# Local attention with a ternary FFN on eight cores: other load and mask orders at the start, projections moved within one step, the last tile in three banks

## The diff under test

- Start: the second half of `wk` is loaded after five of the eight loads of `wft` and not before them. The sum of the absolute values and the scale come before the first mask; key jobs, masks and ternary pairs are in another order.
- Steps 0 and 1: the last two ternary pairs stand apart in step 0 (one after the first mask, one after the first product with the values). The normalisation of step 0 and the statistics and `rstd` behind it go to step 1.
- A step with no output tile that has projections and isn't its block's last (step 21 alone) makes them between its two products with the values.
- Last tile: it accumulates in the three banks of `p_p`, in pieces of 512, 256 and 256 columns, each added and stored by itself. The first half of its `f_proj` goes before the first product with the values.

```diff
@@ -30,6 +30,7 @@
 AR = 2 * KW
 ROWS = NL * KW
 NEG = -1.0e30
+LAST = ((0, 512), (512, 256), (768, 256))
 
 
 def nwin(b):
@@ -443,41 +444,41 @@
                     AF.Copy, scale=wab[:, 13:14]), ("att", i, hf))
                 done += m
 
-        def p_out(t):
-
-            return p_s if t == NO - 1 else p_f
-
-        def f_proj(t):
+        def pieces(t):
+
+
+            if t < NO - 1:
+                return [(512 * k, 512, p_f[:, 512 * k:512 * k + 512]) for k in range(2)]
+            return [(col, n, p_p[:, 512 * k:512 * k + n]) for k, (col, n) in enumerate(LAST)]
+
+        def f_proj(t, ks=range(8)):
             b = out_block(t)
-            acc = p_out(t)
             q.need("tensor", "wft", *[("xnt", b, r) for r in (t, t + 1)])
             if t == NO - 1:
-                q.need("tensor", ("sadd", NW - 1, 1))
+                q.need("tensor", *[("pev", jobs[0] - k) for k in range(1, NP + 1)])
             elif t >= 1:
                 q.need("tensor", ("out", t - 1))
-            for k in range(8):
-                for jh in range(2):
-                    q.do("tensor", lambda e, k=k, jh=jh: e.matmul(
-                        acc[:, 512 * jh:512 * jh + 512], rows_of(b, k, KW * t + 3, KW),
-                        w_b["wft"][:, k * H + 512 * jh:k * H + 512 * jh + 512],
-                        start=(k == 0), stop=False), ("f", t) if (k == 7 and jh == 1) else None)
+            for k in ks:
+                for col, n, acc in pieces(t):
+                    q.do("tensor", lambda e, k=k, col=col, n=n, acc=acc: e.matmul(
+                        acc, rows_of(b, k, KW * t + 3, KW),
+                        w_b["wft"][:, k * H + col:k * H + col + n],
+                        start=(k == 0), stop=False), ("f", t) if (k == 7 and col + n == H) else None)
 
         def o_proj(t):
             i = out_step(t)
-            acc = p_out(t)
             q.need("tensor", *weight("wo", 0), *weight("wo", 1), ("att", i, 0))
-            order = [(k, jh) for k in range(8) for jh in range(2)]
+            order = [(k, p) for k in range(8) for p in pieces(t)]
             if t == NO - 1:
-                order = [(k, jh) for kh in range(2) for jh in range(2) for k in range(4 * kh, 4 * kh + 4)]
-            for k, jh in order:
-                if (k, jh) == (4, 0):
+                order = [(k, p) for kh in (range(4), range(4, 8)) for p in pieces(t) for k in kh]
+            for k, (col, n, acc) in order:
+                if k == 4 and col == 0:
                     q.need("tensor", ("att", i, 1))
                 lo = k * AR + KW * t % AR
-                q.do("tensor", lambda e, k=k, jh=jh, lo=lo: e.matmul(
-                    acc[:, 512 * jh:512 * jh + 512], att[:, lo:lo + KW],
-                    w_b["wo"][:, k * H + 512 * jh:k * H + 512 * jh + 512],
-                    start=False, stop=(k == 7)), ("oh", t, jh) if k == 7 else None)
-            q.point[("o", t)] = q.point[("oh", t, 1)]
+                q.do("tensor", lambda e, k=k, col=col, n=n, acc=acc, lo=lo: e.matmul(
+                    acc, att[:, lo:lo + KW], w_b["wo"][:, k * H + col:k * H + col + n],
+                    start=False, stop=(k == 7)), ("oc", t, col) if k == 7 else None)
+            q.point[("o", t)] = q.point[("oc", t, order[-1][1][0])]
 
         def xr_load(t):
             q.need("sync", ("st", t - NR) if t >= NR else ("ternk", t))
@@ -516,10 +517,12 @@
                     w_b["wft"][:, k * H:(k + 1) * H], wf32[k], AF.Abs, accum_out=wab[:, k:k + 1]),
                     ("wabs", k))
 
-        def wf_scale():
+        def wf_sum():
             q.need("vector", *[("wabs", k) for k in range(8)])
             q.do("vector", lambda e: e.tensor_reduce(
                 wab[:, 8:9], wab[:, 0:8], AX.X, ALU.add), "wsum")
+
+        def wf_scale():
             q.need("tensor", "wsum", t_last[7])
             q.do("tensor", lambda e: e.matmul(
                 p_f[:, 0:1], ones[:, :], wab[:, 8:9], start=True, stop=True), "wtot")
@@ -590,11 +593,11 @@
             x_load(r)
         q.need("gpsimd", ("x", 5))
         weight_load("wk", 0)
-        weight_load("wk", 1)
         q.need("sync", ("w", "wk", 0, 0))
         for k in range(8):
             wf_load(k)
-        q.need("gpsimd", ("wf", 5))
+        q.need("gpsimd", ("wf", 4))
+        weight_load("wk", 1)
         weight_load("wv", 0)
         weight_load("wv", 1)
         weight_load("wo", 0)
@@ -618,12 +621,9 @@
             q_job(1, c)
         for k in range(8):
             wf_abs(k, "vector")
+        wf_sum()
         for c in range(4):
             k_job(0, c, "scalar")
-        scores(0, 0)
-        mask_max(0, 0)
-        for c in range(3):
-            k_job(1, c, "scalar")
         wf_scale()
         terns = list(enumerate((6, 7, 4, 5, 0, 1, 2, 3)))
 
@@ -631,21 +631,26 @@
             for j, k in terns[lo:hi]:
                 wf_tern(j, k)
 
-        some_terns(0, 2)
+        some_terns(0, 1)
+        k_job(1, 0, "scalar")
+        scores(0, 0)
+        mask_max(0, 0)
+        some_terns(1, 2)
         stats(8)
         some_terns(2, 4)
-        k_job(1, 3, "scalar")
+        k_job(1, 1, "scalar")
         for c in range(4, 8):
             exps(0, 0, range(2 * c - 8, 2 * c - 6))
             k_job(0, c, "scalar")
         rstd(8)
+        weights(0, 0)
+        k_job(1, 2, "scalar")
         scores(0, 1)
         mask_max(0, 1)
-        weights(0, 0)
         some_terns(4, 6)
-        for c in range(4, 6):
+        for c in range(3, 6):
             k_job(1, c, "scalar")
-            exps(0, 1, range(4 * c - 16, 4 * c - 12))
+            exps(0, 1, ((0, 1), (2, 3, 4), (5, 6, 7))[c - 3])
         weights(0, 1)
         v_job(0, 0)
         v_evict(0, 0)
@@ -687,13 +692,24 @@
             if qk or n == NW:
                 output_step(s)
                 layer_norm_step(s)
-            if qk:
+            def projections():
                 for c in (2 * w, 2 * w + 1):
                     q_job(b + 1, c)
                     k_job(b + 1, c)
+
+
+            late = qk and t is None and w < BW - 1
+            if qk and not late:
+                projections()
             if n < NW:
                 scores(n, 0)
                 mask_max(n, 0)
+                if s == 0:
+                    some_terns(6, 7)
+                if s == 1:
+                    layer_norm_step(0)
+                    stats(stats_of_step(1))
+                    rstd(stats_of_step(1))
                 v_job(n, 0)
                 v_evict(n, 0)
                 if qk:
@@ -706,34 +722,38 @@
                     output_step(s)
                 scores(n, 1)
                 mask_max(n, 1)
-                if not qk:
+                if not qk and s >= 1:
                     layer_norm_step(s)
             if t is not None and t + 2 < NO and t >= 1:
                 xr_load(t + 2)
             if t is not None and t >= 1:
                 xr_bias(t)
-            if after is not None:
+            if after is not None and s >= 1:
                 stats(after)
             if qk and n < NW:
                 weights(n, 0)
+            if t == NO - 1:
+                f_proj(t, range(4))
             att_v(s, 0)
             att_evict(s, 0)
             if not qk and n < NW:
                 exps(n, 0)
                 weights(n, 0)
+            if s == 0:
+                some_terns(7, 8)
             if n < NW:
                 e_transpose(n, 0)
+            if late:
+                projections()
             if t is not None:
-                f_proj(t)
-            if s == 0:
-                some_terns(6, 8)
+                f_proj(t, range(4, 8) if t == NO - 1 else range(8))
             if n < NW:
                 exps(n, 1, range(4))
             att_v(s, 1)
             att_evict(s, 1)
             if n < NW:
                 exps(n, 1, range(4, 8))
-            if after is not None:
+            if after is not None and s >= 1:
                 rstd(after)
             if n < NW:
                 weights(n, 1)
@@ -749,13 +769,13 @@
             if t is not None:
                 o_proj(t)
         t = NO - 1
-        for jh in range(2):
-            cols = slice(512 * jh, 512 * jh + 512)
-            q.need("vector", ("oh", t, jh), ("xrb", t))
-            q.do("vector", lambda e, cols=cols: e.scalar_tensor_tensor(
-                xr[t % NR][:, cols], p_out(t)[:, cols], wab[:, 12:13], xr[t % NR][:, cols],
-                ALU.mult, ALU.add), ("outh", jh))
-            q.need("sync", ("outh", jh))
+        for col, n, acc in pieces(t):
+            cols = slice(col, col + n)
+            q.need("vector", ("oc", t, col), ("xrb", t))
+            q.do("vector", lambda e, cols=cols, acc=acc: e.scalar_tensor_tensor(
+                xr[t % NR][:, cols], acc, wab[:, 12:13], xr[t % NR][:, cols],
+                ALU.mult, ALU.add), ("outc", col))
+            q.need("sync", ("outc", col))
             q.dma("sync", f"o{t % NR}", lambda e, cols=cols: e.dma_start(
```

## What the kernel has to compute

```python
xn = layernorm(x)                              # x: (2, 16384, 1024) f32
q, k, v = xn @ w_q + b_q, xn @ w_k + b_k, xn @ w_v + b_v   # 16 heads of 64
# each token attends to the 7 tokens around it (offsets -3..3), masked at the ends
scores = einsum('bhsd,bhskd->bhsk', q, k_win) * 0.125
attn = softmax(where(valid, scores, -inf))
out = einsum('bhsk,bhskd->bhsd', attn, v_win)
scale = max(mean(abs(weight)), 1e-5)
w_ternary = clip(round(weight / scale), -1, 1)
x = x + (out @ w_o + b_o) + einsum('bsi,oi->bso', xn, w_ternary * scale)
```

## Baseline

| what | value |
|---|---|
| time, median of 3 runs | 678.42 us (677.29 to 795.39) |
| profiled execution, its own time | 678.97 us |
| span of its slowest core (core 2) | 677.1 us |
| spans of the eight cores | 671.6 to 677.1 us |
| busy: TensorE, VectorE, ScalarE, GpSimd | 93%, 64%, 55%, 13% |
| TensorE busy, 140 to 300 us | 157.12 of 160 us |
| mean granted TensorE clock, core 2 | 0.985 |

### Its profile

The page is one execution under the profiler, slowest core; times in us unless marked ns, Lnnn a source line. Parts: engine busy times, 40 slices in busy tenths (PEclk is TensorE's granted clock), DMA queues, the critical chain, the costliest instruction groups (busy, mean ns, idle before and its releaser), DMA issues.

```text
span 677.1 us, 11621 instructions; the slowest of 8 cores (671.6 to 677.1 us)
## 1 busy us (share of the span) xinstructions
PE 629.9 (93%) x3827; PEld 296.8 (44%) x3890; DVE 434.5 (64%) x534; ACT 374.4 (55%) x1418; POOL 88.1 (13%) x52
## 2 busy tenths in 40 slices
PE   1889986999999999999999999999899999999997
PEld 1344433444444444444444444444344444455543
DVE  6335888777666666666756676666666755566663
ACT  3453665555565545556555655555556555566573
POOL 1203000421111110111111111001011111111110
PEclk9989987999999999999999999999799999999999
DMA  8999997686554655556542665564453433334523
GB/s 192 206 207 283 154 154 164 161 204 140 126 139 127 156 141 139 124 114 131 134 103 84 146 136 141 140 154 112 89 114 86 100 82 94 92 97 106 146 78 93
DMA packets 129946, 91.17 MB, mean 135 GB/s; under 512 B 107872, under 2 KB 116192, under 8 KB 129888
## 3 DMA queue, kind: packets, MB, share of 16 engines
q1 hardware_dynamic: 121440, 82.05, 48.4%
q0 software_dynamic: 8448, 8.39, 8.9%
HBM read 55.82 MB, written 16.78 MB: 107 GB/s over the span
## 4 chain that ended last, share of the span: by engine, by line
PE 85%; DMA 5%; issue 3%; DVE 3%; ACT 3%; POOL 0%; DVEq 0%; ACTq 0%; SPq 0%; POOLq 0%
PE p_p L310 17%; PE p_p L335 16%; PE p_p L292 15%; PE p_f L460 15%; PE p_f L476 14%; PE p_s L363 3%; PE p_a L423 3%; DMA wq_b<-wq 3%; ACT sm L393 2%; DMA et<-en 1%; DVE sm L378 1%; DMA x<-x 1%; DVE en L406 1%; PE p_s L460 1%; PE p_p L553 1%
## 5 line engine op out<-in xcount | busy, mean ns | idle before, releaser
L393 ACT ACTIVATE sm<-sm,nmx 122x128 f32<-122x128 f32 x544 | 210.6, 392 | 15.7 <-DVE nmx L385 15.7
L489 POOL TENSOR_TENSOR xr<-xr,brow 128x1024 f32<-128x1024 f32 x32 | 75.4, 2360 | 507.7 <-DMA xr<-x 452.5
L292 PE MATMUL p_p<-xnt,wq_b 128*128 128x488 bf16 (+1 forms) x576 | 126.2, 367 | 4.0 <-ACT xnt L270 3.7
L310 PE MATMUL p_p<-xnt,wk_b 128*128 128x494 bf16 (+1 forms) x576 | 123.1, 360 | 0.0
L335 PE MATMUL p_p<-wv_b,xnt 128*128 128x512 bf16 x513 | 117.4, 381 | 4.9 <-issue 4.8
L300 ACT ACTIVATE qt<-p_p,bq 128x488 bf16<-128x488 f32 (+1 forms) x72 | 46.1, 640 | 135.6 <-PE p_p L292 135.5
L460 PE MATMUL p_f<-wft_b,xnt 128*128 128x512 bf16 x494 | 114.1, 385 | 0.5 <-DVE xr L494 0.4
L476 PE MATMUL p_f<-wo_b,att 128*128 128x512 bf16 x468 | 107.0, 379 | 5.5 <-issue 4.3
L378 DVE TENSOR_TENSOR sm<-p_s,mk_sb 122x1024 f32<-122x1024 f32 x68 | 82.9, 1219 | 34.1 <-PE p_s L363 34.1
L393 ACT ACTIVATION_READ_ACCUMULATOR sm<-sm,nmx 122x1 f32 x544 | 104.4, 192 | 0.0
L348 ACT CAST v<-p_p 128x512 bf16<-128x512 f32 x68 | 39.0, 576 | 103.1 <-PE p_p L335 103.1
(11 more groups left out here) (62 smaller groups left out, 277.4 us busy)
## 6 DMA issues: line engine op xcount, KB each, us to landing
xr<-x SPq DMA_DIRECT2D x32, 512.0 KB, 5.5
x<-x SPq DMA_DIRECT2D x31, 512.0 KB, 5.5
out<-xr SPq DMA_DIRECT2D x31, 512.0 KB, 3.4
wq_b<-wq POOLq DMA_DIRECT2D x4, 512.0 KB, 13.9
wk_b<-wk POOLq DMA_DIRECT2D x4, 512.0 KB, 15.5
xr<-wft SPq DMA_DIRECT2D x4, 512.0 KB, 11.4
wv_b<-wv POOLq DMA_DIRECT2D x4, 512.0 KB, 15.9
wo_b<-wo POOLq DMA_DIRECT2D x4, 512.0 KB, 25.7
```

Of the source, the lines that this page charges most:

```text
L292: q.do("tensor", lambda e, k=k: e.matmul(bank[:, 0:m], w_b["wq"][:, k * H + 128 * c:k * H + 128 * c + 128], rows_of(b, k, BQ * b + 3, m), ...
L310: q.do("tensor", lambda e, k=k: e.matmul(bank[:, 0:m], w_b["wk"][:, k * H + 128 * c:k * H + 128 * c + 128], rows_of(b, k, BQ * b, m), star ...
L393: q.do("scalar", lambda e, h=h: e.activation(sm[hf][0:TQ, KW * h:KW * h + KW], sm[hf][0:TQ, KW * h:KW * h + KW], AF.Exp, bias=nmx[hf][0:TQ ...
L489: q.do("gpsimd", lambda e: e.tensor_tensor(xr[t % NR][:, :], xr[t % NR][:, :], brow[:, :], ALU.add), ("xrb", t))
```

## Measured

Change in run time: -0.32%.

The kernel after takes 676.12 us (median of 20 runs, lowest 674.68) against 678.50 us before: ratio 0.9968, 95% interval 0.9958 to 0.9978. It is 0.3% faster, where 1.3% was forecast, and outside the forecast range. A few runs, in which the cores of one die ran at a lower clock throughout, are left out of every ratio. In the profiled execution the slowest core is core 3.

The account below looks back on a forecast made before the run. The prediction took the kernel to be bound by TensorE, without slack, for most of its length. Its sum was 678.4 - 5 (step 21) - 3 (start) - 1 (end) = 669.4 us; it predicted 669.5 us, range 664 to 675.

Parts of the forecast that it names:

- The start: Steps 0 and 1: earlier transposes and a shorter VectorE queue before the mask save 3 us; the clock falls anyway.
- Step 21: Near 470 us: about 6.6 us of projections fill TensorE's wait for ScalarE's exponentials and eviction, saving 5 us.
- The idle term: In step 21, TensorE's idle time while waiting for ScalarE goes: 3 us saved.
- The clock term: After the wait in step 21, TensorE's 4 us at clock 0.50 are avoided: 2 to 2.5 us saved.
- The end: Last tile: half the last FFN projection fills the first wait, a 256-column eviction saves some 0.4 us; 1 us counted.
- The way to slower: Second half of wk some 6 us late: TensorE stalls near 65 us, loses clock, time near 679 us; no separate chance.

## Looking back

### Why the prediction was wrong

The main cause of the measured outcome, 2.4 us gained and not 9: moving the normalisation of tile 8, its transposes, and the statistics and `rstd` of tile 9 from step 0 to step 1 costs about 4 us. With this move alone undone, and all else of the change kept, the kernel took 671.75 us (ratio 0.9896), where the whole change on the same chip took 675.81 us (0.9948). That is 1.0% faster than before, inside the forecast range.

- **The start (forecast: 3 us).** The prediction said that the change takes a ternary pair, the normalisation and the statistics out of VectorE's queue ahead of the mask, and counted this as relief. It put at nothing, without a reason, what this work costs in step 1, where it was put: what reads its results there, and what its results overwrite. This is the step that failed. In the mean of the cores, the stretch from the first values product to the first FFN projection became 4.0 us shorter (26.7 to 22.7), but steps 1 to 3 behind it became 3.3 us longer (38.3 to 41.6). With the move undone the two stretches took 23.2 and 37.1 us: the moved work gave 0.5 us of the gain and cost 4.5 us, and the other edits at the start won about 4.6 us, more than the 3 us forecast. That the kernel without the move came so near to the forecast is partly luck: this surplus stands against too little in step 21 and at the end.
- **The mechanism of the loss** is two waits in queues that run in order. ScalarE stood 6.85 us before the `rstd` of tile 9, whose statistics now came in step 1, and held the evictions of step 1 and the next exponentials. VectorE stood 4 to 6 us before the normalisation of tile 9, because its output buffer was still being read by the transpose of tile 7, issued at 102 to 109 us where the kernel before issued it at 88 to 90 us. Issuing this transpose early, with the rest kept, removed VectorE's wait and brought steps 1 to 3 to 39.7 us and the ratio to 0.9926; ScalarE's wait of 6.9 us stayed. The rest of the loss went only when the whole part was undone (37.1 us). How much of that rest is ScalarE's wait, and how much the other work moved, was not separated. The Trainium skill, page "PSUM — Partial Sum Buffer", section "Engine vs sequencer instructions", says that the queues of ScalarE, VectorE and GpSimd are strict FIFO. The trace agrees for ScalarE and VectorE: nothing behind the waiting instruction ran in the 6.85 and 5.45 us.
- **Step 21 (forecast: 5 us, of it 3 us idle time and 2 to 2.5 us of clock).** The mechanism was right and the size too large. Steps 21 and 22 took 35.3 us before (mean; 36.2 on core 2, from which the forecast was read) and 32.4 us after, so 2.9 us, and 3.8 us on core 2. The idle term was counted in full, but the new order has 1.8 us of waits of its own on every core (0.9 us for the eviction of the values, 0.9 us for the mask): the two cores that never lost clock there gained only 1.2 us. The clock term holds for four of the eight cores (they took 2.6 to 2.8 us longer than those two), but two lost 1.4 us and two nothing. With this part alone the ratio was 0.9944, about that of the whole change: the move above had eaten what the other edits at the start won.
- **The end (forecast: 1 us).** 0.3 us came in the mean. The attention product of the last half waits for the same transpose (3.05 us) as forecast. After it VectorE needs 1.53 us for three pieces where two took 1.54 us, and not 0.4 us less: a piece of 256 columns takes 0.47 us, where one of 512 takes 0.75, and both small ones were ready in PSUM before VectorE got to them, so VectorE sets the end.
- **The way to slower (half of `wk` lands late).** It happened in part. TensorE waited 0.6 to 3.7 us for it on six cores, and on the slowest one the clock also fell, to half between 68 and 72 us. But loading it early again moved the wait to the sum of the FFN weights (up to 2.9 us) and gave 677.25 us, ratio 0.9977, against 0.9968 and 0.9948 for the whole change: this is no part of the missing gain.

The stretches add up to 3.7 us in the mean of the cores; the time, set by the slowest core, fell by 2.4 us. In the profiled executions the spread of the cores grew from 5.5 to 8.7 us; why was not tested.

### What to carry to other kernels

Work moved out of a full queue has to be followed to where it lands: list what reads its result and what its result overwrites, on every in-order queue, before counting the relief. Here a normalisation of 0.8 us that moved into the next step took a transfer of 8.3 us with it, and the next normalisation waited for that and not for the 0.8 us. Where the cores of one kernel show different losses, read the saving from all of them: here it was 3.8 us on the slowest core and 2.9 us in the mean.

### What the hardware showed that was not expected

- The same wait of TensorE in step 21 (3.2 us on every core) was followed by a lower clock on six of the eight cores only: the mean granted clock between 455 and 505 us was 1.00 on two cores, 0.97 on two and 0.93 on four, and steps 21 and 22 took 33.6, 35.0 and 36.2 to 36.4 us accordingly.
- A transpose by DMA of one 128 x 1024 bf16 tile landed 3.0 us after its issue at best, and 8.3 us after it in steps 0 to 1, where loads of `xr` and of the bias row were in flight.
- An add of 128 x 256 columns from PSUM took VectorE 0.47 us and one of 128 x 512 columns 0.75 us: half the columns took more than half the time.
